# Graph attention kernel: mask added by VectorE on the way out of PSUM, leaky slope as ScalarE's Prelu in SBUF

## The edit

The mask is kept in fp32, and the matmuls that put it into PSUM are gone. VectorE adds it while it moves the logits from PSUM to SBUF (`masked1`, `masked2`), ScalarE applies Prelu with slope 0.01 in place in SBUF (`leaky1`, `leaky2`), and VectorE's row maximum waits for ScalarE instead of for VectorE's own maximum. In ScalarE's list, `ot_high` and `x_high` each move ahead of one `leaky1`, and `exp1(0)` ahead of `leaky2`. TensorE's wait on the maximum becomes one on the masked logits.

```diff
-        mask = sb("mask", [P, N], BF16)
+        mask = sb("mask", [P, N])
@@ z2_products
-                nc.tensor.matmul(ps[:, 0:2 * N], identb[:, :], mask[:, :].unsqueeze(1).to_broadcast([P, 2, N]),
-                                 start=True, stop=False)
                 after(pe, S["t2"], q, 3)
-                nc.tensor.matmul(ps[:, 0:2 * N], t2_left[:, :], t2_right[:, :, :], start=False, stop=True)\
+                nc.tensor.matmul(ps[:, 0:2 * N], t2_left[:, :], t2_right[:, :, :], start=True, stop=True)\
                     .then_inc(S["z2"], 1)
@@ z_products
-                nc.tensor.matmul(ps[:, :], identb[:, :], mask[:, :].unsqueeze(1).to_broadcast([P, H, N]),
-                                 start=True, stop=False)
                 after(pe, S["t1"], p, H + 1)
-                nc.tensor.matmul(ps[:, :], t1_left[:, b], t1_right[:, b], start=False, stop=True)\
+                nc.tensor.matmul(ps[:, :], t1_left[:, b], t1_right[:, b], start=True, stop=True)\
                     .then_inc(S["z"], 1)
@@ step of TensorE
-                after(pe, S["lm1"], t.back(2), 2, 1)
+                after(pe, S["zm1"], t.back(2), 2, 1)
@@ ScalarE (leaky2 in the same way, after zm2)
             def leaky1(p, b):
                 if p.there():
-                    after(act, S["z"], p, 2, b + 1)
-                    nc.scalar.activation(att[:, b].rearrange("p h n -> p (h n)"), bank[Z_BANK[b]][:, :], ACT.Copy,
-                                         scale=SLOPE).then_inc(S["l1"], 1)
+                    after(act, S["zm1"], p, 2, b + 1)
+                    flat = att[:, b].rearrange("p h n -> p (h n)")
+                    nc.scalar.activation(flat, flat, ACT.Prelu, alpha=SLOPE).then_inc(S["l1"], 1)
@@ step of ScalarE
                 g_high(t.back(4), 1)
+                ot_high(t.back(5))
                 leaky1(t.back(2), 0)
-                ot_high(t.back(5))
+                x_high(Pair(t.off + 1, PAIRS))
                 leaky1(t.back(2), 1)
-                x_high(Pair(t.off + 1, PAIRS))
                 elu_exp(t.back(3), 0)
...
                 d_high(t.back(5))
+                exp1(t.back(2), 0)
                 leaky2(t.back(4))
-                exp1(t.back(2), 0)
                 elu_exp(t.back(3), 2)
@@ VectorE (masked2 and row_max2 in the same way)
-            def max1(p, b):
-                if p.there():
-                    after(dve, S["l1"], p, 2, b + 1)
-                    flat = att[:, b].rearrange("p h n -> p (h n)")
-                    nc.vector.tensor_tensor(flat, bank[Z_BANK[b]][:, :], flat, ALU.max).then_inc(S["lm1"], 1)
+            def masked1(p, b):
+                if p.there():
+                    after(dve, S["z"], p, 2, b + 1)
+                    nc.vector.tensor_tensor(att[:, b], bank[Z_BANK[b]][:, :].rearrange("p (h n) -> p h n", h=H),
+                                            mask[:, :].unsqueeze(1).to_broadcast([P, H, N]),
+                                            ALU.add).then_inc(S["zm1"], 1)
             def row_max1(p, b):
                 if p.there():
-                    after(dve, S["lm1"], p, 2, b + 1)
+                    after(dve, S["l1"], p, 2, b + 1)
                     nc.vector.tensor_reduce(nm1[:, b], att[:, b], AX_X, ALU.max, negate=True).then_inc(S["nm1"], 1)
@@ step of VectorE
-                max1(t.back(2), 0)
+                masked1(t.back(2), 0)
                 ot_low(t.back(5))
-                max1(t.back(2), 1)
+                masked1(t.back(2), 1)
                 elu_values(t.back(3), 0)
                 elu_values(t.back(3), 1)
                 row_max1(t.back(2), 0)
                 row_max1(t.back(2), 1)
                 norm_end(t.back(6))
-                max2(t.back(4))
+                masked2(t.back(4))
```

More of the change, by code:

```diff
@@ L189, in graph_layers @@
             x_hi x_lo x_db ax ax_hi ax_lo b v0 bn0 mv0 ve0 rs0 x1 x1_hi x1_lo x1b c x1t f f_sb
-            s1a s1b s1c s1d s1 s1t t1 z l1 lm1 nm1 e1 rc1 pn pt pt_hi pt_lo
+            s1a s1b s1c s1d s1 s1t t1 z zm1 l1 nm1 e1 rc1 pn pt pt_hi pt_lo
             y y_hi y_lo h h_e h_u h_v h_hi h_lo g g_hi f2
-            s2a s2b s2c s2d s2 s2t t2 z2 l2 lm2 nm2 e2 rc2 pt2 pt2_hi pt2_lo o ov oe ou o_sb vb
+            s2a s2b s2c s2d s2 s2t t2 z2 zm2 l2 nm2 e2 rc2 pt2 pt2_hi pt2_lo o ov oe ou o_sb vb
             tr ot_hi ot_lo d1 relu d_hi d_lo d2 yv bn1 mv1 ve1 rs1 q r bn2 mv2 ve2 rs2 out
@@ L449, in z_products @@
                 ps = bank[Z_BANK[b]]
-                if p.off == 0 and b == 0:
-                    pe.wait_ge(S["mask"], 1)
-                nc.tensor.matmul(ps[:, :], identb[:, :], mask[:, :].unsqueeze(1).to_broadcast([P, H, N]),
-                                 start=True, stop=False)
                 after(pe, S["t1"], p, H + 1)
-                nc.tensor.matmul(ps[:, :], t1_left[:, b], t1_right[:, b], start=False, stop=True)\
+                nc.tensor.matmul(ps[:, :], t1_left[:, b], t1_right[:, b], start=True, stop=True)\
                     .then_inc(S["z"], 1)
@@ L643, in leaky2 @@
                 if q.there():
-                    after(act, S["z2"], q)
-                    nc.scalar.activation(att2[:, :, :].rearrange("p b n -> p (b n)"), bank[Z2_BANK][:, 0:2 * N],
-                                         ACT.Copy, scale=SLOPE).then_inc(S["l2"], 1)
+                    after(act, S["zm2"], q)
+                    flat = att2[:, :, :].rearrange("p b n -> p (b n)")
+                    nc.scalar.activation(flat, flat, ACT.Prelu, alpha=SLOPE).then_inc(S["l2"], 1)
             def exp2(q):
@@ L778, in _ @@
                 .then_inc(S["mask"], 1)
+            dve.wait_ge(S["mask"], 1)
             dve.wait_ge(S["ad1"], 1)
@@ L888, in first_scaled, with masked2, row_max2 @@
                                                 ALU.subtract, ALU.mult).then_inc(S["x1"], 1)
-            def max2(q):
+            def masked2(q):
+                if q.there():
+                    after(dve, S["z2"], q)
+                    nc.vector.tensor_tensor(att2[:, :, :], bank[Z2_BANK][:, 0:2 * N].rearrange("p (b n) -> p b n", b=2),
+                                            mask[:, :].unsqueeze(1).to_broadcast([P, 2, N]),
+                                            ALU.add).then_inc(S["zm2"], 1)
+            def row_max2(q):
                 if q.there():
                     after(dve, S["l2"], q)
[L893 to L898, removed]
                     nc.vector.tensor_reduce(nm2[:, :], att2[:, :, :], AX_X, ALU.max, negate=True).then_inc(S["nm2"], 1)
@@ L953, in o_elu, with row_max1 @@
                                                    op0=ALU.max, op1=ALU.add).then_inc(S["o_sb"], 1)
-            def max1(p, b):
+            def masked1(p, b):
[4 more added lines that the diff above has]
+                                            ALU.add).then_inc(S["zm1"], 1)
+            def row_max1(p, b):
                 if p.there():
                     after(dve, S["l1"], p, 2, b + 1)
-                    flat = att[:, b].rearrange("p h n -> p (h n)")
-                    nc.vector.tensor_tensor(flat, bank[Z_BANK[b]][:, :], flat, ALU.max).then_inc(S["lm1"], 1)
-            def row_max1(p, b):
-                if p.there():
-                    after(dve, S["lm1"], p, 2, b + 1)
                     nc.vector.tensor_reduce(nm1[:, b], att[:, b], AX_X, ALU.max, negate=True).then_inc(S["nm1"], 1)
```

## The program it belongs to

```python
def _gat_heads(x, adj, W, a):                  # x [B,N,F], W [H,F,O] -> [B,H,N,O]
    O = W.shape[-1]
    Wh = jnp.einsum('bnf,hfo->bhno', x, W)
    f1 = jnp.einsum('bhno,ho->bhn', Wh, a[:, :O])
    f2 = jnp.einsum('bhno,ho->bhn', Wh, a[:, O:])
    e = f1[:, :, :, None] + f2[:, :, None, :]
    e = jnp.where(e > 0, e, 0.01 * e)
    e = jnp.where(adj[None, None] > 0, e, -1e9)
    attn = jax.nn.softmax(e, axis=-1)
    return jnp.einsum('bhnm,bhmo->bhno', attn, Wh)
```

## Where the time went without the edit

| what | value |
|---|---|
| median of 3 runs | 1809.95 us (1806.81 to 1810.08) |
| the profiled execution | 1806.87 us, span 1805.1 us |
| TensorE matmuls busy | 1737.3 us (96% of the span) |
| VectorE busy | 1679.3 us (93%) |
| ScalarE busy | 1421.7 us (79%) |
| GpSimd busy | 1317.4 us (73%) |
| chain that ended last | TensorE 90%, VectorE 6%, ScalarE 2% |

### One profiled run, no edit

The page is one execution under the profiler, slowest core; times in us unless marked ns, Lnnn a source line. Parts: engine busy times, 40 slices in busy tenths (PEclk is TensorE's granted clock), DMA queues, the critical chain, the costliest instruction groups (busy, mean ns, idle before and its releaser), DMA issues.

```text
span 1805.1 us, 38954 instructions
## 1 busy us (share of the span) xinstructions
PE 1737.3 (96%) x13632; PEld 1637.6 (91%) x13632; DVE 1679.3 (93%) x3602; ACT 1421.7 (79%) x3849; POOL 1317.4 (73%) x1813
## 2 busy tenths in 40 slices
PE   6899999999999999999999999999999999999994
PEld 6799999999999999999999999999999999999983
DVE  3689999999999999999999999999999999999985
ACT  3688888888888888888888888888888888888872
POOL 3577787777777777777787777777778777777763
PEclk8899999999999999999999999999999999999996
DMA  5000000000000000000000000000000000000000
GB/s 166 7 13 25 13 25 25 13 25 25 13 25 25 13 24 25 13 25 25 14 24 25 19 19 25 25 13 25 25 13 24 25 13 25 25 13 13 13 13 18
DMA packets 40834, 41.96 MB, mean 23 GB/s; under 512 B 2752, under 2 KB 40384, under 8 KB 40640
## 3 DMA queue, kind: packets, MB, share of 16 engines
q1 hardware_dynamic: 40640, 39.47, 7.3%
HBM read 22.69 MB, written 16.78 MB: 22 GB/s over the span
## 4 chain that ended last, share of the span: by engine, by line
PE 90%; DVE 6%; ACT 2%; issue 1%; POOL 1%; DMA 0%; DVEq 0%; SPq 0%; POOLq 0%
PE bank L260 26%; PE bank L262 25%; PE bank L261 25%; DVE x L887 4%; PE bank L398 3%; PE bank L378 2%; PE bank L455 2%; PE bank L452 2%; PE bank L500 2%; PE bank L464 2%; PE bank L425 1%; PE bank L387 1%; PE bank L299 0%; PE bank L323 0%; PE bank L363 0%
## 5 line engine op out<-in xcount | busy, mean ns | idle before, releaser
L1114 POOL TENSOR_TENSOR h_lo<-hv,h_hi 128x512 fp32r<-128x512 f32 x256 | 339.6, 1327 | 231.1 <-ACT h_hi L610 231.0
L260 PE MATMUL bank<-y_hi,w_hi 128*128 128x256 f32 x1024 | 299.9, 293 | 0.0
L260 PE MATMUL bank<-wo_hi,h_hi 128*128 128x258 f32 x1024 | 295.9, 289 | 0.5 <-POOL h_lo L1114 0.5
L262 PE MATMUL bank<-wo_hi,h_lo 128*128 128x258 f32 x1024 | 290.1, 283 | 0.0
L261 PE MATMUL bank<-wo_lo,h_hi 128*128 128x258 f32 x1024 | 287.9, 281 | 0.0
L261 PE MATMUL bank<-y_lo,w_hi 128*128 128x256 f32 x1024 | 287.2, 281 | 0.0
L262 PE MATMUL bank<-y_hi,w_lo 128*128 128x256 f32 x1024 | 286.6, 280 | 0.0
L604 ACT ACTIVATE elu<-bank 128x512 f32<-128x512 f32 x256 | 152.1, 594 | 70.5 <-PE bank L262 67.7
L260 PEld LDWEIGHTS bank<-y_hi,w_hi 128*128 128x128 f32 x1024 | 193.4, 189 | 7.6 <-issue 0.3
L706 ACT ACTIVATE att<-att,nm 128x128 f32<-128x128 f32 x512 | 198.5, 396 | 0.3 <-DVE nm L964 0.3
L261 PEld LDWEIGHTS bank<-wo_lo,h_hi 128*128 128x128 f32 x1024 | 194.8, 190 | 2.5
(11 more groups left out here) (165 smaller groups left out, 6267.0 us busy)
## 6 DMA issues: line engine op xcount, KB each, us to landing
x_in<-in_x SPq DMA_DIRECT2D x64, 256.0 KB, 3.0
out_x<-out_sb SPq DMA_DIRECT2D x64, 256.0 KB, 3.3
x1b<-in_w_heads_t SPq DMA_DIRECT2D x1, 1024.0 KB, 7.9
heads_in<-in_w_heads SPq DMA_DIRECT2D x1, 1024.0 KB, 8.5
hv<-in_w_t SPq DMA_DIRECT2D x1, 512.0 KB, 6.2
hv<-in_w_out_t SPq DMA_DIRECT2D x1, 512.0 KB, 5.0
out_sb<-in_w_out_t SPq DMA_DIRECT2D x1, 512.0 KB, 5.9
elu<-in_w SPq DMA_DIRECT2D x2, 256.0 KB, 8.0
```

The lines of the kernel that those rows point to most:

```text
L260: nc.tensor.matmul(ps, a_hi, b_hi, start=start, stop=False)
L262: return nc.tensor.matmul(ps, a_lo, b_hi, start=False, stop=stop)
L1114: nc.gpsimd.tensor_tensor(h_lo[:, hc].rearrange("p c b n -> p c (b n)"), hv[:, h % 2], plain(h_hi[:, hc]).rearrange("p c b n -> p c (b n)" ...
```

## Forecast, written ahead of the run

TensorE and VectorE were taken to bound the kernel together. A net VectorE loss of 0.85 us a step, 53 us over 62 steps, less 9 for small waits, gave 1810 + 44 = 1854 us, range 1800 to 1876.

## Measured

Run time went up by 1.9%.

The changed kernel takes 1844.55 us in the median (1843.45 to 1846.61) against 1810.01 us before: a ratio of 1.0193, with a 95% interval of 1.0173 to 1.0213. It is slower by 34.5 us, clear of the noise; whether it is slower by more than 2% the interval leaves open.

A forecast was written before the change was run, and what follows sets the result against it.

The forecast's parts named there:

- the three mask matmuls taken off TensorE would only become waiting: TensorE, each step: three mask matmuls removed, 0.55 us a step, 35 us in all, which only become waiting.
- the delay would reach TensorE at its wait for `x1`: TensorE's existing wait for VectorE's x1: VectorE's net 0.85 us a step reaches it, 53 us over 62 steps.
- VectorE would lose 1.1 us a step to the round trip: VectorE after the second masked add: waits for ScalarE's second Prelu, then the ELU exponential, losing 1.1 us a step.
- the new operations cost what the old ones did: ScalarE and VectorE: as many operations of the same size as before, only the order turns round.
- a load of its function table at each switch: ScalarE: Prelu and exponential share no table, four switches a step at 1.28 us, far above 1900 us; chance 5%.
- VectorE had almost no time to spare: VectorE in the old step: almost no free time, one clear wait of 0.25 us, for an ELU exponential.
- took off 9 us by feel: VectorE's small waits that fold in: 9 us taken off the 53 us loss, leaving 44.

## Looking back

### Why the prediction was right in direction and too large in size

**The main cause.** I forecast 1854 us, a loss of 44. The change made the kernel 34.5 us slower (1844.55 us against 1810.01) because of where the Prelu stands in ScalarE's fixed list, and not because of what it costs. The Prelu has to wait for VectorE's masked add, where the Copy it replaced needed only TensorE's logits. Behind it in the list stands the ELU exponential that VectorE needs for its next operation. So VectorE, after its second masked add, waits for two operations of ScalarE in a row, 1.19 us in each of some 62 steps; its waits for ELU exponentials grew from 19.8 to 77.8 us over the whole run. Two runs pin this down from both sides. The old kernel, with its mask matmuls and maximum, and one wait added that makes ScalarE hold the exponential back until VectorE's second maximum is done, took 1843.26 us, with a wait of VectorE of 1.18 us in the same place. The changed kernel, with all of its operations and only ScalarE's list reordered so that the exponentials go first, took 1787.06 us, 24 us less than the old kernel.

**That the three mask matmuls taken off TensorE would only become waiting: right.** I read their cost as 0.55 us a step, 35 us in all. With them put back, the changed kernel took 1845.56 us, 1 us more, and TensorE's new wait for `v0`, VectorE's input of the first layer norm, fell from 46.6 to 16.0 us. They are worth their price only where TensorE sets the pace: without them and with nothing else changed the old kernel took 1779.49 us, 29 us less.

**That the delay would reach TensorE at its wait for `x1`, the result of the first layer norm: wrong.** I named that wait because the old kernel had it, 14.5 us in all. It stayed, at 14.4 us. The delay arrived at `v0`, for which TensorE had waited once before (0.8 us) and now waited 60 times, 46.6 us in all. That TensorE would have to wait longer for VectorE was right; the place was not.

**That VectorE would lose 1.1 us a step to the round trip: right.** The trace shows a wait of 1.19 us at the named place, from the named chain: masked add, Prelu, exponential, ELU value. Counted from the first masked add (in the old kernel the first maximum), the ELU value starts 1.12 us later.

**That the new operations cost what the old ones did: right within 0.03 us.** The masked add has a mean of 683 ns against the maximum's 682; the 128x512 Prelu takes 633 ns against the Copy's 602, on an engine that is idle for a fifth of the time. ScalarE goes over between exponential and Prelu four times a step, and I gave 5% to a load of its function table at each switch; the whole trace of the changed kernel has one load:

```profile
L581 ACT ACT_TABLE_LOAD x1 | 1.3, 1283 | 0.7 <-PEq L1220 0.7
```

The Trainium skill, on the page "ScalarE: Activation LUTs" in the section "Table sets: the hidden batching unit", says that cheap functions such as relu and copy are in every table set. The trace agrees for this kernel's Relu and Copy beside the exponential, and shows the same of Prelu: one load of 1.28 us in all.

**That VectorE had almost no time to spare, so that it and TensorE bounded the old kernel together: wrong, and this is the step that made the size too large.** I took the one labelled wait of VectorE, 0.25 us in a step, as all that would fold in, got 0.85 us net and 53 us, and took off 9 us by feel. The step grew by 0.58 us, from 26.87 to 27.45, which makes 36 us: 17 came off where I took 9. The guess had the right sign and brought the forecast near, but that was luck and no reading of the rows.

What I should have asked is how short VectorE's step gets once TensorE hurries. The old kernel without its mask matmuls gives a bound: its step is 26.35 us and TensorE still sets the pace there (idle for 0.18 us of it), so at least 0.52 us of each old step was slack of VectorE. TensorE set the old pace, as the chain that ended last had said (90% TensorE). The changed kernel's step less its one wait, 27.45 - 1.19 = 26.26 us, comes out close to it. Piece by piece, the two timelines of VectorE give the 0.58 us: +1.12 us from the first masked add to the first ELU value; -0.35 from there to the row maximum, where the old wait of 0.25 us had been; -0.34 in small pieces further on, the largest 0.13 and 0.10; and +0.15 for the pair of operations that ends the first layer norm (`first_scaled`), which took 1.97 us instead of 1.81. So 0.69 us folded in where I had counted 0.25, and 0.15 that I had at nothing was added.

A second mis-reading came in the runs. I expected that moving the second Prelu alone, behind the two ELU exponentials, would bring some 65 us. It brought 11 (1833.36 us): the first Prelu still held the exponential back, a wait of 0.51 us a step, and VectorE's last norm took 0.51 us longer, ending just behind GpSimd's operation as before.

### What to carry to other kernels

When an operation moves from "reads TensorE's result" to "reads VectorE's result", look in its engine's fixed list at what stands behind it: that is what is delayed, and if VectorE needs it next, the two engines take turns instead of overlapping. Put operations whose inputs are ready earlier in front of those that wait for the other engine; here that alone was 57 us of 1845. And an engine 97% busy in a step need not bound the kernel: here the labelled wait was 0.25 us where at least 0.52 was slack. A run with less work on the suspected pace setter shows how much shorter the other engine's step can get at least.

### What the runs showed of the hardware

The two operations of VectorE that end the last layer norm (`norm_end`: tensor_scalar, 128x256 fp32, from SBUF to SBUF) did not have a duration of their own. In the changed kernel and in the run with the second Prelu moved behind the two ELU exponentials they start at different distances from GpSimd's `x1_low` (the low part of `x1`), take 1.74 and 2.25 us, and end 0.16 us behind it both times. In the changed kernel, VectorE and GpSimd:

```profile
917.48 1.74 DVE L1016 TENSOR_SCALAR out_sb<-r_sb,mv,rs 128x256 f32<-128x256 f32 x2
```

```profile
917.71 1.35 POOL L1132 TENSOR_TENSOR x_lo<-x,x_hi 128x512 fp32r<-128x512 f32 x1
```

GpSimd ends at 919.06 and VectorE at 919.22; with the late Prelu it is 913.60 and 913.76. The distance is not fixed: with ScalarE's list reordered so that the exponentials go first the pair starts at 914.45, just before `x1_low` at 914.52, takes 1.85 us and ends 0.49 us behind it.

Where a `tensor_scalar` of 128x512 runs with GpSimd idle it takes 0.43 us (the first ELU value, at 914.17 in the changed kernel). The same operation on the same shape for the ELU of the second attention layer's output (`o_elu`) started while GpSimd was at work, took 1.40 us, and ended 0.29 us behind GpSimd:

```profile
905.55 1.40 DVE L946 TENSOR_SCALAR oe<-oe 128x512 f32<-128x512 f32 x1
```

```profile
905.38 1.28 POOL L1124 TENSOR_TENSOR x1b<-x,beta_all 128x512 f32<-128x512 f32 x1
```

The Trainium skill, on the page "SBUF — State Buffer" in the section "SBUF: two separate sides", calls the port pair that the two engines share an exclusive lock: a GpSimd operation and a VectorE operation of the kind that uses both ports do not share it, the one that starts first has it for the whole instruction, and the other fully blocks. The long durations, and ends that follow GpSimd's and not VectorE's own start, agree with it. No run here took GpSimd's operation away, so that the lock is the reason stays argued, not shown. It matters for readings like this one: an operation of VectorE that seems long may hide slack, and an earlier start may gain nothing.
